# Weight slices of 2048 instead of 1024 columns in a three-place ring, in a scan and ternary feed-forward kernel

**Profile.** The page is one execution under the profiler, slowest core; times in us unless marked ns, Lnnn a source line. Parts: engine busy times, 40 slices in busy tenths (PEclk is TensorE's granted clock), DMA queues, the critical chain, the costliest instruction groups (busy, mean ns, idle before and its releaser), DMA issues.

```text
span 1337.3 us, 21085 instructions; the slowest of 8 cores (1323.8 to 1337.3 us)
## 1 busy us (share of the span) xinstructions
PE 1015.7 (76%) x5049; PEld 473.5 (35%) x5094; DVE 1008.6 (75%) x1253; ACT 896.9 (67%) x1366; POOL 794.5 (59%) x1242
## 2 busy tenths in 40 slices
PE   0355523341498859999999869999999999999994
PEld 0112100010143324444444434444444444444442
DVE  1488998765889896888999976888887887863330
ACT  2699969998797799765666877566666656642221
POOL 2486589889887587666564757584653744523001
PEclk9975755575699979999999999999999999999998
DMA  8768976688959654574356206252450433405424
GB/s 170 262 204 267 303 186 189 192 264 281 315 173 254 197 176 162 96 215 164 99 129 183 64 17 173 49 189 75 116 138 17 148 101 89 142 17 158 142 92 129
DMA packets 64859, 211.88 MB, mean 158 GB/s; under 512 B 7137, under 2 KB 11617, under 8 KB 64482
## 3 DMA queue, kind: packets, MB, share of 16 engines
q1 hardware_dynamic: 56194, 189.57, 43.8%
q0 software_dynamic: 8544, 20.97, 10.2%
HBM read 201.07 MB, written 22.02 MB: 167 GB/s over the span
## 4 chain that ended last, share of the span: by engine, by line
PE 25%; DVE 25%; issue 18%; ACT 13%; POOL 8%; DMA 8%; DVEq 1%; POOLq 0%; ACTq 0%; SPq 0%
DVE s_s L823 15%; PE p_gu L550 12%; PE p_dn L588 7%; ACT p_ab L667 5%; POOL s_dun L1002 4%; DVE s_qs L907 2%; PE p_b L481 2%; DVE s_h L903 2%; DMA stg<-wgs 2%; PE p_y L494 2%; DMA s_w<-wdT 2%; ACT stg L705 2%; PE p_wo L514 1%; DVE s_bn L784 1%; ACT s_sg L730 1%
## 5 line engine op out<-in xcount | busy, mean ns | idle before, releaser
L823 DVE TENSOR_TENSOR_SCAN s_s<-p_ab,s_state,s_dun 128x512 bf16<-128x512 f32 (+1 forms) x512 | 492.3, 1003 | 77.5 <-ACT p_ab L667 41.6
L667 ACT ACTIVATE p_ab<-s_dl,s_nega 128x512 f32<-128x512 bf16 (+1 forms) x640 | 376.9, 599 | 223.3 <-DVE s_s L823 221.6
L1002 POOL TENSOR_SCALAR s_dun<-s_uT,s_bprm 128x512 f32<-128x512 bf16 (+1 forms) x512 | 299.9, 611 | 242.1 <-DVE s_s L823 240.2
L494 PE MATMUL p_y<-s_s,s_ident 128*128 128x512 bf16 (+1 forms) x612 | 164.9, 397 | 191.0 <-DVE s_s L823 183.3
L550 PE MATMUL p_gu<-s_tu,s_q1T 128*128 128x512 fp8e4 x1024 | 238.1, 385 | 19.9 <-ACT s_sg L730 11.3
L588 PE MATMUL p_dn<-s_td,s_h 128*128 128x512 fp8e4 x1024 | 234.0, 383 | 6.8 <-DMA s_td<-tdq 5.4
L550 PE MATMUL p_gu<-s_tg,s_q1T 128*128 128x512 fp8e4 x1024 | 231.6, 380 | 1.1 <-ACT s_q1T L696 0.8
L823 DVE TENSOR_TENSOR_SCAN s_s<-p_ab,s_dun 128x512 bf16<-128x512 f32 x128 | 150.8, 1213 | 29.1 <-ACT p_ab L667 19.3
L494 PEld LDWEIGHTS p_y<-s_s,s_ident 128*128 128x128 bf16 x640 | 62.0, 105 | 285.5 <-issue 254.2
L550 PEld LDWEIGHTS p_gu<-s_tu,s_q1T 128*128 128x128 bf16 x1024 | 99.4, 99 | 144.1 <-issue 35.4
L588 PEld LDWEIGHTS p_dn<-s_td,s_h 128*128 128x128 bf16 x1024 | 99.4, 98 | 123.4 <-issue 14.3
(11 more groups left out here) (87 smaller groups left out, 1111.1 us busy)
## 6 DMA issues: line engine op xcount, KB each, us to landing
s_td<-tdq SPq DMA_DIRECT2D x128, 512.0 KB, 5.0
stg<-wgs SPq DMA_DIRECT2D x64, 512.0 KB, 6.0
stg<-wdns SPq DMA_DIRECT2D x64, 512.0 KB, 6.3
s_x<-x SPq DMA_DIRECT2D x32, 512.0 KB, 5.3
stg<-wus SPq DMA_DIRECT2D x26, 512.0 KB, 5.9
out<-s_x SPq DMA_DIRECT2D x16, 512.0 KB, 5.4
out<-s_f POOLq DMA_DIRECT2D x16, 512.0 KB, 5.6
s_w<-wdT POOLq DMA_DIRECT2D x3, 2048.0 KB, 21.8
```

The costliest lines, as they stand in the source:

```text
L494: i = h.matmul(p_y[:, 0:ln], s_ident[:], s_s[:, (4 * u + n) % 12, 0:ln], start=(u % 4 == 0 and n == 0), stop=(u % 4 == 3 and n == 3))
L667: h.activation(out=p_ab[:, k % 2, 0:LEN[q]], in_=s_dl[:, BUF[q], dc, OFF[q]:OFF[q] + LEN[q]], func=AF.Exp, scale=s_nega[:, k % 128:k % 128 ...
L823: h.tensor_tensor_scan(s_s[:, k % 12, 0:LEN[q]], p_ab[:, k % 2, 0:LEN[q]], s_dun[:, DUN_AT[k]:DUN_AT[k] + LEN[q]], s_state[:, k % 128:k % ...
L1002: h.tensor_scalar(s_dun[:, DUN_AT[k]:DUN_AT[k] + LEN[q]], du(q, dc), s_bprm[:, k % 128:k % 128 + 1], 1.0, ALU.mult, ALU.mult).then_inc(g_d ...
```

**Starting point.**

- time, median of 3 runs: 1337.06 us (1336.45 to 1337.95)
- profiled execution: time / span of its slowest core: 1338.78 / 1337.3 us
- PE, DVE, ACT, POOL busy: 1015.7, 1008.6, 896.9, 794.5 us
- DMA read / written: 201.07 / 22.02 MB

**Computes.**

```python
# each sequence: x is [2048, 1024]
u = layernorm(x)
delta = softplus(u @ Wd.T + bd)
state_t = exp(-delta_t * a_pos) * state_(t-1) + delta_t * b_param * u_t   # 16 states per channel
x1 = x + layernorm((state.sum over the 16) @ Wo.T + bo)
# feed-forward part, 1024 -> 4096 -> 1024
wq(w) = clip(round(w / mean|w|), -1, 1) * mean|w|     # one mean for the whole matrix
aq(v) = round(v * 127 / max|v|) / 127 * max|v|        # a row at a time
v = layernorm(x1)
h = silu(aq(v) @ wq(w_gate).T) * (aq(v) @ wq(w_up).T)
out = x1 + layernorm(aq(h) @ wq(w_down).T)
```

**Patch.** The slices are 128x2048 instead of 128x1024, so there are 16 per matrix instead of 32; the ring has three places of 8 KB per partition instead of five of 4 KB. Nine wide slices of up are parked instead of 19 narrow ones. The signs of a slice of down are written into the first quarter of the slice's own place (`tern`), in place of the four buffers `s_tq`, and the place is free once they are stored. The sums of the first nine slices of down, which run between the signs of the parked slices, are all on VectorE. A slice of gate or up now fills half a row of `s_tg` or `s_tu`; the signs wait until a parked slice that lies in the same memory has been read. All `ORDER_*` strings are spelled anew (left out here).

```diff
-NSTG = 5
-NSL = 32
+NSTG = 3
+NSL = 16
+SW = 2048
...
-PARK = 19
+PARK = 9
...
 def on_act(wi, j):
-    return j % 4 != 3 and not parked(wi, j)
+    return j % 4 != 3 and not parked(wi, j) and (wi < 2 or j >= PARK)
...
+DSLOT = [RING[PSEQ.index(("P2", 2, j))] % NSTG for j in range(NSL)]
+NTQ = [DSLOT[:j + 1].count(DSLOT[j]) for j in range(NSL)]
...
-        stg = est.enter_context(nc.sbuf_tensor("stg", [128, NSTG, 1024], F32))
+        stg = est.enter_context(nc.sbuf_tensor("stg", [128, NSTG, SW], F32))
...
-        s_tq = SB("s_tq", [128, 4, 1024], FP8)
+        SB("s_end", [128, 1024], F32)
...
+        def tern(j):
+            return stg[:, DSLOT[j], 0:SW // 4].bitcast(FP8)
...
                         n = RLIST[r - NSTG]
-                        if PSEQ[n][0] == "P2":
+                        if PSEQ[n][:2] == ("P2", 2):
+                            h.wait_ge(d_tq[r % NSTG], 16 * NTQ[PSEQ[n][2]])
+                        elif PSEQ[n][0] == "P2":
                             h.wait_ge(a_sg, N2[n + 1])
...
             def stores_td():
                 for j in range(NSL):
-                    h.wait_ge(a_sg, 65 + j)
-                    h.dma_start(out=d_td[j // 4][:, (j % 4) * 1024:(j % 4 + 1) * 1024],
-                                in_=s_tq[:, j % 4, :]).then_inc(d_tq[j % 4], 16)
+                    h.wait_ge(a_sg, 2 * NSL + 1 + j)
+                    h.dma_start(out=d_td[j // 2][:, (j % 2) * SW:(j % 2 + 1) * SW], in_=tern(j)
+                                ).then_inc(d_tq[DSLOT[j]], 16)
                     yield
...
                         h.wait_ge(g_mg, N2[i + 1])
+
+                        if wi < 2 and j % 4 == 0 and (wi == 0 or j > 0):
+                            h.wait_ge(a_sg, N2[PSEQ.index(("P2", 1, j // 4 + (3 if wi == 0 else -1)))] + 1)
                         if wi < 2:
-                            o = (s_tg, s_tu)[wi][:, j // 4, (j % 4) * 1024:(j % 4 + 1) * 1024]
+                            o = (s_tg, s_tu)[wi][:, j // 2, (j % 2) * SW:(j % 2 + 1) * SW]
                         else:
-                            o = s_tq[:, j % 4, :]
-                            if j >= 4:
-                                h.wait_ge(d_tq[j % 4], 16 * (j // 4))
+                            o = tern(j)
```

More of the change, by code:

```diff
@@ L43 @@
 ORDER_SP = (
-    "x2p5xpxp15xp3xp6xp2xp99op4xpop4xpopqpqpqpqpqpqpqxpqpqpqpqmpqopqpqpqpqx2pqpqpqpqpqpqpqpqxpqpqpqxq5xr1"
-    "9nr5or3xroxr5or2xrox2r8x3r8oxr2or3xr3oxr3or5xr16oxror3xr12or4or24"
+    "x2p3x2p3xp3xp3xp6xp47op2xpop2xpqpqoqp2xq2pqpmopxq2xp2qpqxpq2xp2xq2pq2r19nr3or2xr4oxoxr8ox2r8x3r8oxor"
+    "2xr4or2xr8oxr8oxr4or2xr18or2or26"
 )
 ORDER_PE = (
-    "a4b4sb2sbsbsas3asapsabsb2s2bsb2sb2s2ps16cscs7dcs2g4sgpdgcsg6sg5sg8dagsg3sg8sgdgsg4sg3sg4ag2sasasbsbg"
-    "bgsbg2bsgbgbsbg3sg3sg4sg4sg11sg2sg2sg3csg4sg5sgdcgsg3sg5sg4sg3dgcg5sg3sg6sg2sdgcasg6sg4sg8sgsg3sg3sg"
@@ L50 @@
-    "3sagbab2dsab2gsbg3sg2sb2gsgbgbgsg4b2sgbg2sb2g2sbg3sg3sg4scgsg2sg3sg3cdcgsg4sg3sg2dgsg2sg3sg4sg3sg4sg"
-    "2cg2dgsg2sg2sg2sgsg3sg5sg3sgsg4sg7sgsg2sgsg2sg2sg2sgdgsgsg3sgsg5sg7sgsg2sgsgcsg2sgsg4sg3sg2dgcsgsg8s"
-    "g2sg2dgsg3sgsg4sg3sgsg5sg7sgsg2sgsg2sg2sg4sg3sgsg2cg4cg6dg9dg63"
+    "a4b3asb2sasbsb2s2pasabsb2s2b2sb2sbsps19cscs4dcsgdcpsg3sg5sg4sg4dg2sg2sg6sg2sgadgsg6sg4sag4sgagasbsbg"
+    "4sb2sg5sb2sgbg2bsg4sg2sg6sg3sg9sg2sg3sg3csgcsg4sg2dg2sgcsg3sg2dcsg6sg6sg3dg4sg2sg2sg3sg2agsg5sg6sg3d"
@@ L53 @@
+    "g4sg2sg2sg3sg2agbsbabsbg2sag4sb2gsgb2gsb2g5sgb2sgbg2sb2g2sbg3sg2sg4sgcsgscsg3sg4dcg4sg3sgdg2sg2sg4sg"
+    "3sg3sg2sg4sg4dg2sg2sgsgsg2scsg2sg2sg6sg4sg3sg3dg3sgsgsg2sgsg2sg2sg3csg3sgsg5cg4sdg3sg2sg3sg3sg4sg3sg"
+    "sg4sg5dgsg2sgsg2sgsg2sg2sg4sg3sgsg4sg7sgsg2sgsgsg3sgsg4sg3sg3cgcg11dg2dg68"
 )
 ORDER_ACT = (
-    "a2p5apap2b2s2psbs2psbs2psbs2bs2psps2pspsypsps2psbs2psps2pbs2psaspsaps2ysasps2psasps2bs2psps2psbs2psy"
-    "sbs2p2sbsbs2bsbs2bs5ys6pspsps2psps2psps2psysps2psps2psp2spspsps2psp2sps2yps2p2sps2pspsp2s2psps2psps2"
@@ L57 @@
[L57 to L61, removed]
@@ L62 @@
-    "ys11fs6cs2ys4gs7ygs2ds4cs4t4s6ys3ds2fs8gs4ys7gs4tst3s5ys11fs4ys4gs9gyct2ct2dfgdgt4fg2t4ft4f"
+    "a2p3a2pbps2bs2ps2basps2bs2ps2ps2bsbs2ps2yps2ps2bs2bas2ps2ps2asaps2bs2yps2ps2bsbs2bsbs3bsbsysbs6ps2ps"
+    "ps2ps4ps2ysps3psps2ps7ps2ys2ps4ps3ps3ps2ysps3ps2ps3ps2ps3ps2ysps3ps2ps3ps2ps3ps2ysps3ps2cps3ps2cps3p"
+    "s2psyps2ps2ps2dps2csds2cs3psgs2yps2ps3gs2p3ds6gs2yps2ps3gs2ads6ps2gs2yps2pasps2gs2psas2as2ps2bs2ypsb"
+    "pststsbs2bs2t2s4bs2ybs2bs2bs2fs5gs6ysgs4t4s11fsyst2stscsts2cs6ds3fys3cs4gs2ds3cs3gs2ystst3ds11fs2ys4"
@@ L63 @@
+    "gs2as5gs3tstyt2ds11fs6gs2yasbs2bs2abs2bs2as3gs2ybs2bs4bs2bsb2tstststs2bs2ybs2bs2bs2bs2bs2fs5gs2ys8cs"
+    "7csysgs3tdcts2t2s5ds4ys2fs4gs10ys2gs5tst3ds10ys8fs6cs2ys4gs6gs4ys2tst3ds13ys5fs9gs2ys3cs8gs2tct2s2ty"
+    "ds10fs8gs2ys9gs5yt4ds17ys2fs8gs5ys7gs5t4s4ys14fs2ys6gs6ygc2t4dfdg2t4fg2t4ft4f"
 )
 ORDER_DVE = (
-    "a2pa2pa2sps5ps10ps5ps4as2ps3as2psps3p2s4ps6ps5pspsp2spspspsp2spspsp2spspspsp2spspsps2ps2ps18ps5ps5ps"
-    "35cs3cs19ps3dps3es2ps3ds2cpsps2es2gpsgs2dgsg2s2cs2g2sgsg3s3aeg5s2ds3esg2rgsg3s3rg2s4gs2g2s3as2ag2sgs"
@@ L67 @@
[L67 to L70, removed]
+    "a4pa2s4ps3as7ps2as8p2s3ps4ps9psps2psps2ps2psps2psps2p2sp2s2psps12ps2psps2psps2ps58cs5cs4dsps3es2ds2e"
@@ L71 @@
+    "sp2s3ps2cs3cg2sgsg2s4dsgeg5s8adg2rsgsg2s5eg2s5gs2g3s3a2g2rsgsg2s3as2g2sgs9g3s2rs24fg2sgsg2s5g2sgsg3s"
+    "10rs3fs5cs2csds3es3ds3es6fcg2s3dgsg2s4eg2sgsg3s13as6frcg2sgs3g2ds3eg3s2g3s13as6a2g2fgs3rs6g2s5gs5gsg"
+    "s3g3s2rs20fs2g2s2gs2g2s6cs6ds2cseg3sg3s2ds2rcs2es5ds4es2fs2g2s2gs2g2s8g2s2gs2g3s2rs18fs6cs6dg3s2g2s2"
+    "es2g2s2gs3g3s2rs18fs9g2sgs2g2s2cs6ds2g2eg4s2rcs6ds4es2fs8g2sgs2g2s8g2sgs2g3s2rs19fs8g2s2gs2g2s8g2sgs"
+    "2g3s2rs18fs8g2s2gs2g2s2g2cgcg3d2re2fg11rfg11rf2"
 )
 ORDER_POOL = (
-    "a4b2s4b2s2vsbs2b2s3vb2s2bvsbs2bs2vas3vsas2bs3vbs2bvsbs2as2vsas3vs4vs2bs2vs3vsbs3vsbs2bsvsbsbsbsvsb2s"
@@ L74 @@
[L74 to L78, removed]
@@ L79 @@
-    "bsws2bvsbsb2s3vs6b5fs3vs2vscs3ds2vs3vs2vs2cs4dsvs4vcs4vs3vds4vfs3vs4vs4vs4vscs5vs4vs4vsvs2ds4vfs3vs4"
-    "vs4vs4vs4vs4vs4vs4vs4vsfs5vs3vs2vs4vs32fs6cs6ds13cs4ds11fs40fs11cdcdf4"
+    "a4b2s4as3vb2sbs2bvsas3bsvbsasbs2vbsbs2vsbs4vb3s2bs2vas4vs3bsvs4vbsbs2bsvbs3vsb2sws2b2svb2s2b2psvspsp"
+    "sps3vsps4vps3vpspsvspbsb2s3vs2ps4vps4vps4vps3vps2vsps3psvsps3vps2ps2vsps2vsps3psvsps3vps2ps2vsps2vsp"
+    "s3psvsps3vps2ps2vspscs3dsvcs3vs2ds2vs3vps3vsps2pcs3vps2ds2vp2csws3vsps3vpds2asvs4vs3vsps3vsps2pas2vp"
@@ L81 @@
+    "sas2vspsas2vsps4vps2bspbsvs4vbs2bs2vs4vbs2bs2vbws2b2s4vbs3vb4sbsbvsfs4vs4vs4vs3vs4fs4vsvcs3ds3vcs3ds"
+    "3v2s4vs2fcs3dsvws2vs4vs4vs4vs4vsas4vs2fvscs3ds3vs2vs4vs4vs4vsas4vs2afs3vbsvsbsas2vsb2s4vs3bsvbs4vbs2"
+    "b8s2vbsbsbs2vsbs2bsvbs3bsvbsws2bvsbs4vs3bs2b5s2vbs2fs4vs2vcs4ds4vsvcs3vds2vs2cs5vds4vs2vs2fs3vs4vs4v"
+    "s4vs4vs4vs4vs4vs4vsfs6v2s2cs4ds2vsvs4vs4vs4vs4vs4vs4vs4vfs3vsvs10cs4ds6cs4ds8fs43fs43fs8c2d2f4"
 )
@@ L201, in build_nc @@
     d_bo = ext("bo", [1, D])
-    d_w = (ext("wgs", [NSL, 128, 1024]), ext("wus", [NSL, 128, 1024]), ext("wdns", [NSL, 128, 1024]))
+    d_w = (ext("wgs", [NSL, 128, SW]), ext("wus", [NSL, 128, SW]), ext("wdns", [NSL, 128, SW]))
     d_ident = ext("ident", [128, 128], BF16)
@@ L249, in build_nc @@
         s_state = SB("s_state", [128, KC * NST], BF16)
-        s_acc = SB("s_acc", [128, 96], F32)
+        s_acc = SB("s_acc", [128, 3 * NSL], F32)
         s_asum = SB("s_asum", [128, 4], F32)
@@ L296, in park @@
         def park(j):
-            if j < 15:
-                return (s_tu, s_tg)[(j + 1) // 8][:, (j + 1) % 8, :].bitcast(F32)
-            return s_h[:, j - 15, :].bitcast(F32)
+            if j < 7:
+                t = (s_tu, s_tg)[(j + 1) // 4]
+                return t[:, (j + 1) % 4 * 2:(j + 1) % 4 * 2 + 2, :].rearrange("p a b -> p (a b)").bitcast(F32)
+            return s_h[:, 2 * (j - 7):2 * (j - 7) + 2, :].rearrange("p a b -> p (a b)").bitcast(F32)
         def slice_of(i):
@@ L309, in build_nc @@
         d_wl = SEM("d_wl")
-        d_tq = [SEM(f"d_tq{i}") for i in range(4)]
+        d_tq = [SEM(f"d_tq{i}") for i in range(NSTG)]
         d_xs = [SEM(f"d_xs{i}") for i in range(2)]
@@ L372, in slices @@
                             continue
-                        if j >= 15:
+                        if j >= 7:
                             h.wait_ge(v_bo2, 1)
@@ L400, in loads_td @@
                     if i == 0:
-                        h.wait_ge(a_sg, 96)
-                        for s in range(4):
-                            h.wait_ge(d_tq[s], 16 * 8)
+                        h.wait_ge(a_sg, 3 * NSL)
+                        for s in range(NSTG):
+                            h.wait_ge(d_tq[s], 16 * DSLOT.count(s))
                     if i >= 4:
@@ L545, in gate_up @@
                     if tc == 0 and j == 0:
-                        h.wait_ge(a_sg, N2[max(PSEQ.index(("P2", w, 16 * grp + 15)) for w in range(2)) + 1])
+                        h.wait_ge(a_sg, N2[max(PSEQ.index(("P2", w, 8 * grp + 7)) for w in range(2)) + 1])
                     bank_free(j % 5)
@@ L705, in weights @@
```

(13 more changed lines are left out.)

**After the run.** Change in run time: -0.29%.

The changed kernel takes 1333.49 us (median of 13 runs) beside 1337.09 us for the kernel before; the ratio is 0.9971, 95% interval 0.996 to 0.9982. That is 3.6 us faster, where 10 us had been forecast.

A forecast was written before the change was run, and what follows sets the result against it. Until the gated unit's weights are ready the elementwise engines bound the kernel; afterwards TensorE is almost full. Half of ScalarE's gain of at least 20 us was counted for the end: 1337 - 10 = 1327 us, range 1303 to 1350 us.

The forecast's parts named there:

- Whatever shifts the first down product shifts the end by about as much: From first down product to kernel end: a shift of that start moves the end about equally, as later slack is small.
- At least 20 us off ScalarE: ScalarE's sums: 57 narrow ones, 70.2 us with accumulator reads, become 22 wide ones, 50.1 us, saving at least 20 us.
- Half of that gain, 10 us, reaches the first down product: Up to the first down product: half of ScalarE's gain, 10 us, counts there and at the end.
- VectorE's 15.5 us of sums: VectorE, nearly full at 150 to 200 us: 26 wide sums for 39 narrow ones add at most 15.5 us.
- The rival, places held until the store has landed: Ring in the down pass: held places stretch 116 us to 128, ending at about 1347 us; chance of slower 0.30.
- a store add 5.32 us: Ring in the down pass: each slice keeps its place 5.32 us more, until its signs are stored.

**Why the prediction was right in direction and three times too large.**

The main cause of the small gain: what ScalarE was spared came back as waiting between ScalarE and VectorE. Up to the first down product, on the slowest cores, ScalarE works 28 us less (377.0 us after 404.9) but stands 33 us longer for scans (70.7 after 37.7); VectorE works as long as before (391.7 after 392.6) and stands 20 us longer for exponentials (45.0 after 24.6). So by the median of the cores the first down product comes only 3.4 us earlier, and the kernel is 3.6 us faster (1333.49 us after 1337.09).

- **"Whatever shifts the first down product shifts the end by about as much": right to within 5 us.** From the first to the last down product it was 814 us before and 817 us after, and between 816 and 819 us in five altered kernels, whether their first down product came at 492 or at 505 us. For a gain of 3.4 us even 3 us count: by the median of the cores the last down product is only 0.3 us earlier, on the slowest cores 3.3.
- **"At least 20 us off ScalarE": right.** Its busy time up to 500 us fell from 400.5 to 378.1 us (the sums of the ten 50 us stretches). But it feeds the scans with exponentials, of which only two can stand ready, and in the first chunk its waits for scans grew from 15.7 to 36.3 us. It was relieved, and then it stood.
- **"Half of that gain, 10 us, reaches the first down product": this step failed.** The weights of gate and up were done 9.5 us earlier, close to the 10, but that was partly luck: by their last sign VectorE had started 143 scans where it had started 156, so scans had been put off. The gain was then carried on to the first down product as if nothing lay between. From the first gate/up product (11.6 us earlier) to the first down product VectorE now starts 63 scans instead of 57, which is 7.6 us more of scans, and that stretch grew by 8.2 us, from 142.5 to 150.7. Of the 10 us, 3.4 arrived.
- **VectorE's 15.5 us of sums were the reason for counting half; the waiting between the two engines had no term.** The sums did grow by about 12 us up to the first down product (26 of 2.26 us for 39 of 1.19), and VectorE's work stayed the same only because the new order starts 216 scans before that moment instead of 226. That the sums count was shown by letting the nine moved ones read 8 of 2048 columns: 1327.23 us (0.9933 of the kernel before, 0.9904 to 0.9962), about 5 us less than the changed kernel. They are not the only pace: 20 us of work removed brought the scans of the first chunk forward by 7.6 us, since the wait for exponentials grew from 34.7 to 41.9 us.
- **Wide instructions hold up the exponentials.** With ScalarE's signs of gate and up in two halves, with an exponential between, the scans of the first chunk ended 4.3 us earlier, the first down product started 5.4 us earlier, and the kernel took 1329.19 us (0.9951 of the kernel before, 0.9933 to 0.9969), with more work on ScalarE. So the width itself took part of the gain. How the rest of the extra waiting divides between ScalarE's wide sums, VectorE's wide sums and the new order was not measured.
- **The rival, places held until the store has landed: its mechanism is refuted, though its number fitted.** It gave 128 us for the pass over down, and the pass did take 126.5 us, from 359.6 to 486.1, where it took 116.5. That was luck: with the places free at the sign the pass took 126.3 us, and the time stayed (0.9991 of the kernel before, 0.9956 to 1.0025). Nor did a store add 5.32 us: in the changed kernel it landed after 3.2 us (median). With the rounding and the signs of down cut to 8 of 2048 columns, some 55 us less work, the first down product came only 5.7 us earlier. What changed beside this is the order: GpSimd's steps of the pass now stand among 55 of its products for scans (the 159th to the 214th), where they stood among 40 (177 to 217). That this sets the length fits these runs but was not tested with another order.
- **Neither part gains alone.** Wide slices with the sums shared as before took 1.0029 (0.9993 to 1.0066) of the time before; the sums moved to VectorE with narrow slices took 1.0038 (1.0024 to 1.0053). Only both together, with the new order, gave 0.9971 (0.996 to 0.9982). For these two runs the order was altered only where the sums moved; an order spelled for each might do better, so how much of the 3.6 us belongs to the new order stays open.

The Trainium skill ("TensorE: Matmul & The Clock Gate", section "Architectural detail: the array is 16× 32×32, not 1× 128×128", queue depths) says that ScalarE's and VectorE's queues are strictly first in, first out. The trace agrees: the exponential that a scan waits for starts at 271.58 us, as the sign before it ends, which began at 269.68 us and took 2.00 us.

**What to carry to other kernels.**

When an engine that is full also feeds another in small steps, look at how many steps it can run ahead (here two exponentials, 2.4 us of scans) before its instructions are made longer: what wide instructions save in fixed cost can come back as waiting on both sides. Follow a gain to the moment that sets the end, and count what the fixed order puts between; a step that comes earlier may only mean that other work was put off. A rival that foretells the right number is not yet the cause; the trace and one run with its mechanism taken away decide.

**What the runs showed of the hardware.**

Doubling the columns shows what each instruction costs beside its columns, by twice the narrow time less the wide time: the absolute sum on ScalarE 2 x 1.044 - 1.896 = 0.19 us, the sum on VectorE 2 x 1.194 - 2.260 = 0.13 us, the sign to fp8 2 x 1.134 - 1.988 = 0.28 us, and scaling with rounding on GpSimd 2 x 1.192 - 2.042 = 0.34 us. The largest is GpSimd's. Each sum on ScalarE has a read of its accumulator behind it, 0.19 us more. The Trainium skill ("VectorE: DVE Perf Modes", section "The TRN2 errata — SBUF-src ops pay a fixed extra latency per instruction") gives such a fixed cost, 224 cycles at 1.2 GHz or 0.19 us for ScalarE, which agrees with the sum; the sign, which also reads its bias from memory, stands 0.09 us above it. For VectorE its table has 58 cycles at 0.96 GHz, 0.06 us, half of what is measured here; the remark under the table puts the measured term at about 150 cycles, 0.16 us, which is nearer to the 0.13 us.
